# A vision-transformer tower on eight cores: the turned activations cut at feature 128 instead of feature 96

## The chip, the cores and the metric

The kernel runs on the 8 NeuronCores of one Trainium2 chip. Each core gets its own 4 of the 32 images and a full copy of all weights, and the cores never talk to each other. The metric is device time in microseconds (us) of the slowest core. TensorE (called PE in the profile, its weight loads PEld) multiplies matrices, VectorE (DVE) and ScalarE (ACT) work on vectors, GpSimd (POOL) does small vector work, and SyncE (SP) only starts transfers (DMAs).

## The reference, cut to what matters

A token has D = 192 features, an image has 37 tokens. All arithmetic is in fp32. The two layers that the change touches are the first mixture of experts and the second attention:

```
h = tokens(x)
h = h + latent_attention(layernorm(h))
# first mixture: 8 experts, all are computed, a gate picks two per token
y = layernorm(h)
gate = top2(softmax(gelu(y @ w1 + b1) @ w2 + b2))
z = gelu(y @ down_w[e] + down_b[e])          # 192 -> 256 for each e
h = h + layernorm2(y + sum_e gate_e * (z @ up_w[e]))
# second attention: one product "w" is query, key and value at once
w = layernorm(h) @ w_qkv                       # 192 -> 768
h = h + (weights from the squares of w, applied to w) @ w_out + b_out
h = h + second_mixture(layernorm(h))          # 8 experts and a shared one
```

## The kernel before, in words

One core holds 4 images x 37 tokens = 148 tokens, in two pairs of images (p = 0 and 1) of 74 tokens. After each of the four layer norms the activations lie with tokens on partitions; PE turns them (`turn_pe`, line 286), so that features lie on partitions, and ACT or DVE copies the turned tile out of PSUM (`turned_out`, line 307). A product over 192 features doesn't fit the 128 rows of PE, so it is made of two. For the first three layers the features are cut in halves of 96 (`DH`): `product` (line 322) issues one matmul of features 0-95 and one of 96-191 into the same PSUM region. In fp32 one matmul is two records in the trace, so a product is four.

The last layer, the second mixture, is already cut another way: features 0-127 in one matmul (`hidden1_first`, line 351) and features 128-191 in a second one of 64 rows (`hidden1_last`, line 360), whose weights and activations lie on partitions 0-63 for one tile and on partitions 64-127 for the next, with the two tiles in different PSUM banks.

The order of the work on every engine is written out by hand, one straight list for each engine, with semaphores between them. Around the change:

- First mixture, PE (lines 957 to 990): turn both pairs, two warming matmuls, the router product (line 963), `hidden0(0)` (the two 128-wide tiles of expert 0, which is 8 records), the two logits matmuls (line 978), `hidden0(1)` to `hidden0(7)`, and then `down0`, which multiplies the activated tiles by the up weights (line 989), pair 0 first.
- ACT applies Gelu to one tile at a time (line 498), as soon as an expert's two tiles are done, and puts the gate's tanh behind the fourth tile (line 502). DVE works out the gates from the logits (lines 652 to 675) and adds up the experts (line 683).
- Second attention, PE (lines 1025 to 1045): turn pair 0, `w(0)` (6 tiles, line 996), nine warming matmuls, turn pair 1, the first half of `w(1)`, the token logits of pair 0, the second half of `w(1)`, and the rest of the attention. ACT squares and copies a pair's six tiles from one bank (line 507).
- `keep_warm` (line 383) issues matmuls on zeros, a fixed number at fixed places.
- `plain` (line 184) is an extra semaphore instruction that is put between a wait and the instruction that the wait is for: at every `bn_stats` and `bn_aggr` of the norms on DVE, ahead of every turn on PE, and at four other places.
- SP starts all loads of weights in one list (lines 395 to 424), in the order in which they are needed. The down weights of the first mixture come in 4 DMAs whose rows are contiguous for 4 KB, `w_qkv` in one DMA with rows of 6 KB.

Of the kernel before, what the change touches and what calls it, by code (L numbers as in the profile page):

```python
# [71 lines left out]
NDN0 = 4  # L72
# [7 lines left out]
def body(nc, a, ctx):  # L80
# [33 lines left out]
    w1 = sb("w_router0", [DH, 2, 96])  # L114
    dn0 = sb("w_ffn0_down", [DH, T0, 2, 128])
    up0 = sb("w_ffn0_up", [128, T0, D])
    qkv = sb("w_qkv", [DH, QJ, 2, 128])
# [17 lines left out]
    xt = [sb("turned%d" % k, [DH, 2, NT]) for k in range(FFN1)]  # L135
# [46 lines left out]
    wait_taken = sem("wait_taken")  # L182

    def plain(eng):

        eng.sem_inc(wait_taken, 1)
# [5 lines left out]
    dn0_in, up0_in = [sem("ffn0_down%d_in" % k) for k in range(NDN0)], sem("ffn0_up_in")  # L192
# [38 lines left out]
    TURN_B = {ATT0: (2, 3), FFN0: (7, 0), ATT1: (2, 3), FFN1: (4, 7)}  # L231
# [20 lines left out]

    def bank(b, q=128, n=512, at=0):
        return banks[0:q, b, at:at + n]
# [8 lines left out]
    def norm_stats(dve, s, p, src, ready, n):  # L263
        dve.wait_ge(ready, n)
        plain(dve)
        dve.bn_stats(stats[:, s, p, 0:6], src[:, p, :]).then_inc(st[p], 1)

    def norm_mean(dve, s, p):
        dve.wait_ge(st[p], s + 1)
        plain(dve)  # L270
# [15 lines left out]
    def turn_pe(pe, k, p):  # L286
        pe.wait_ge(xns[p], k + 1)
        plain(pe)
        for i in range(2):
            mm = pe.transpose(bank(TURN_B[k][p], DH, RT, RT * i), xn[k][:, p, DH * i:DH * (i + 1)], ident[0:RT, 0:RT])  # L290
        mm.then_inc(turned[p], 1)

    def turn_parts(pe, p):

        pe.wait_ge(xns[p], FFN1 + 1)
        plain(pe)
# [10 lines left out]
    def turned_out(eng, k, p, copy):  # L307

        eng.wait_ge(turned[p], k + 1)
        copy(xt[k][:, :, pair(p)], bank(TURN_B[k][p], DH, 2 * RT).rearrange("q (i n) -> q i n", i=2)).then_inc(xt_out[p], 1)  # L310
# [29 lines left out]

    def probs_out(eng, p, copy):
# [4 lines left out]
        copy(own[:, :, 0:4:3, :], probs.rearrange("q i g n -> q g i n")).then_inc(p_out[p], 1)  # L346

# [42 lines left out]
    GATE0_AT, GATES_TURN_AT, GATES_OUT_AT = 3, 2, 0  # L390

    with nc.Block() as block:
        @block.sync
        def _(sp):
# [11 lines left out]
            sp.dma_start(w1[:].rearrange("q s n -> q (s n)"), a["w_router0"]).then_inc(w1_in, 16)  # L406
# [7 lines left out]
            sp.dma_start(qkv[:].rearrange("q j s n -> q (j s n)"), a["w_qkv"]).then_inc(qkv_in, 16)  # L414
# [54 lines left out]
        def _(act):  # L469
# [26 lines left out]
            for t in range(T0):  # L496
# [674 lines left out]
```

## Time and profile before

| what | value |
|---|---|
| median of 3 runs | 105.21 us (104.19 to 117.92) |
| the profiled execution | 104.51 us |
| its span on the slowest core (core 7) | 102.6 us |
| spans of the eight cores | 101.1 to 102.6 us |
| PE busy | 95.8 us, 93% of the span |
| weight loads busy | 72.8 us, 71% |
| DVE, ACT, POOL busy | 54%, 23%, 10% |
| the chain that ended last, by engine | PE 77%, DVE 7%, DMA 7% |
| its costliest line | line 325, the matmuls of `product`, 14% |
| granted TensorE clock | 0.998 of the full 2.4 GHz on core 7 |

The busy share of PE is an average and holds warming matmuls (22.1 us of it), so it doesn't say where the time is to be had. The chain that ended last does: it is followed back from the last instruction, at each step to what released it, and a stretch in which it runs through one engine without a gap is a stretch which that engine sets. Behind the span lie 1.9 us of the execution that the trace of the core doesn't hold.

### The profile page before, as it was taken

The page shows a single profiled execution, that of the slowest core. Times are in us where ns is not written, and L with a number is a line of the kernel's source. Part 1 is how long each engine was busy: PE and PEld are TensorE (multiplying, and loading weights), DVE is VectorE, ACT ScalarE, POOL GpSimd, SP SyncE. Part 2 cuts the span into 40 slices and gives each one's busy share as a digit, 9 for nine tenths or more (in the row PEclk, how much of TensorE's full clock was granted, in tenths as well). Part 3 has the DMA queues.
Part 4 walks back from the last instruction along what each step waited for, and adds up shares of the span by engine and source line. Part 5 has one row for each costly group of instructions (what it writes and reads, how often), then busy time and mean ns, then how long its engine had stood idle before and what let it go on. Part 6 is the DMA issues. An engine that isn't in the chain of part 4 may idle for free.

```text
span 102.6 us, 1871 instructions; the slowest of 8 cores (101.1 to 102.6 us)
## 1 busy us (share of the span) xinstructions
PE 95.8 (93%) x719; PEld 72.8 (71%) x719; DVE 54.9 (54%) x193; ACT 23.8 (23%) x56; POOL 9.9 (10%) x21
## 2 busy tenths in 40 slices
PE   5996879999999999999999999999999999999970
PEld 1275235887639999888594776576449999999950
DVE  5301585475850841668877046977438042799240
ACT  5000026224413567400103150700100150060100
POOL 0000136000152000002422200001210000000000
PEclk9999999999999999999999999999999999999999
DMA  2989999999999999999996000000000036000001
GB/s 55 221 226 265 233 241 265 275 374 212 192 360 193 228 238 177 222 240 175 249 289 259 17 3 0 0 6 0 0 3 0 2 87 185 0 0 0 0 0 44
DMA packets 5578, 14.20 MB, mean 138 GB/s; under 512 B 849, under 2 KB 1752, under 8 KB 5314
## 3 DMA queue, kind: packets, MB, share of 16 engines
q1 hardware_dynamic: 5470, 14.03, 56.3%
q8 instruction: 5, 0.08, 0.4%
q10 hardware_dynamic: 100, 0.06, 0.2%
q14 instruction: 3, 0.02, 0.1%
HBM read 13.97 MB, written 0.12 MB: 137 GB/s over the span
## 4 chain that ended last, share of the span: by engine, by line
PE 77%; DVE 7%; DMA 7%; SPq 3%; issue 2%; POOL 1%; DVEq 0%
PE banks L325 14%; PE banks L387 11%; PE banks L989 10%; PE banks L358 9%; DMA const<-in_const 7%; PE banks L365 5%; PE banks L371 5%; PE banks L1018 4%; PE banks L1011 3%; PE banks L378 2%; PE banks L907 2%; PE banks L945 2%; PE banks L927 2%; PE banks L917 1%; SPq L400 1%
## 5 line engine op out<-in xcount | busy, mean ns | idle before, releaser
L387 PE MATMUL banks<-zeros_to_keep_warm 128*1 128x512 bf16 x81 | 22.1, 403 | 1.4 <-DVE zeros_to_keep_warm L544 1.2
L387 PEld LDWEIGHTS banks<-zeros_to_keep_warm 128*1 128x1 bf16 x81 | 5.6, 85 | 10.2 <-issue 2.2
L275 POOL TENSOR_TENSOR rstd<-mean_var,minus_half 74x1 f32<-74x1 f32 x10 | 5.6, 556 | 60.4 <-DVE mean_var L271 60.3
L989 PE MATMUL banks<-w_ffn_up,hidden 128*74 128x192 f32 x64 | 10.8, 326 | 0.0
L989 PEld LDWEIGHTS banks<-w_ffn_up,hidden 128*74 128x74 f32 x64 | 9.2, 145 | 1.4 <-issue 0.3
L358 PE MATMUL banks<-turned_parts,w_gate_up_first 128*128 128x148 f32 x72 | 9.8, 293 | 0.0
L358 PEld LDWEIGHTS banks<-turned_parts,w_gate_up_first 128*128 128x128 f32 x72 | 9.2, 190 | 0.2 <-issue 0.2
L325 PE MATMUL banks<-turned,w_ffn_down 96*128 96x148 f32 x64 | 8.5, 290 | 0.0
L325 PEld LDWEIGHTS banks<-turned,w_ffn_down 96*128 96x128 f32 x64 | 8.2, 190 | 0.0
L313 ACT ACTIVATE turned<-banks 96x148 f32<-96x148 f32 x5 | 1.5, 293 | 25.5 <-PE banks L290 25.5
L339 DVE TENSOR_TENSOR hidden<-hidden,gates_spread 128x148 f32<-128x148 f32 (+1 forms) x22 | 5.9, 307 | 2.6 <-DMA gates_spread<-gate_rows 2.3
L683 DVE SCALAR_TENSOR_TENSOR mixture<-banks,gate_steps,mixture 74x192 f32<-74x192 f32 x14 | 5.8, 412 | 2.1 <-PE banks L989 1.7
L325 PEld LDWEIGHTS banks<-turned,w_qkv 96*128 96x128 f32 x48 | 5.6, 191 | 0.9 <-issue 0.4
L498 ACT ACTIVATE hidden<-banks,pack 128x148 f32<-128x148 f32 x16 | 5.3, 383 | 3.2 <-PE banks L325 3.2
L325 PE MATMUL banks<-turned,w_qkv 96*128 96x74 f32 x48 | 6.0, 278 | 0.0
L890 PE MATMUL banks<-w_tok,shared_by_attentions 128*74 128x192 f32 x24 | 5.2, 374 | 0.8 <-DMA w_tok<-in_w_tok 0.8
L829 DVE TENSOR_TENSOR hidden<-hidden,banks 128x444 f32<-128x444 f32 x6 | 3.7, 614 | 4.0 <-ACT hidden L526 3.7
L890 PEld LDWEIGHTS banks<-w_tok,shared_by_attentions 128*74 128x74 f32 x24 | 3.9, 170 | 2.7 <-DMA w_tok<-in_w_tok 2.1
L526 ACT ACTIVATE hidden<-banks 128x444 f32<-128x444 f32 x6 | 3.3, 542 | 8.2 <-PE banks L365 8.2
L365 PE MATMUL banks<-turned_parts,w_gate_up_last 64*128 64x148 f32 x72 | 5.1, 292 | 0.0
L371 PE MATMUL banks<-hidden,w_ffn_down 128*128 128x148 f32 x36 | 4.9, 294 | 0.0
L365 PEld LDWEIGHTS banks<-turned_parts,w_gate_up_last 64*128 64x128 f32 x72 | 4.6, 187 | 0.3 <-issue 0.3
(159 smaller groups left out, 118.1 us busy)
## 6 DMA issues: line engine op xcount, KB each, us to landing
w_gate_up_first<-in_w_gate_up SPq DMA_DIRECT2D x3, 768.0 KB, 18.9
w_gate_up_last<-in_w_gate_up SPq DMA_DIRECT2D x6, 384.0 KB, 20.0
w_ffn_down<-in_w_ffn_down SPq DMA_DIRECT2D x1, 1728.0 KB, 21.4
w_ffn_down<-in_w_ffn_down SPq DMA_DIRECT2D x4, 384.0 KB, 10.0
w_ffn_up<-in_w_ffn_up SPq DMA_DIRECT2D x1, 1536.0 KB, 16.2
gates_spread<-gate_rows SPq DMA_DIRECT2D x1, 666.0 KB, 5.8
w_tok<-in_w_tok SPq DMA_DIRECT2D x2, 288.0 KB, 5.0
w_qkv<-in_w_qkv SPq DMA_DIRECT2D x1, 576.0 KB, 18.1
```

What stands on the lines that cost most here:

```text
L275: pool.tensor_tensor(rstd[:, s, p:p + 1], mv[:, s, p, 1:2], mhalf[:], ALU.pow).then_inc(rs[p], 1)
L325: mm = pe.matmul(out, w[:, i], xt[k][:, i, t], start=(i == 0), stop=(i == 1))
L339: dve.tensor_tensor(z[q0:q1, t], z[q0:q1, t], gb[q0:q1, e], ALU.mult).then_inc(zg1, 1)
L358: pe.matmul(hidden1_tile(b, s, k), gu_a[:, BT * b + s, k], xp[:, 0], start=(s == 0), stop=False)
L365: mm = pe.matmul(hidden1_tile(b, s, k), gu_b[half, BT * b + s, k], xp[half, 1], start=False, stop=(s == BT - 1))
L371: mm = pe.matmul(bank(OUT1_B[0], n=NT), dn1[:, t, 0:128], z[:, t], start=(t == 0), stop=(t == T1 - 1))
L387: pe.matmul(bank(b, 1), warm[:, 0:1], warm[:], start=True, stop=True)
L498: act.activation(z[:, t], bank(HID0_B[t // 2 % 3], n=NT, at=NT * (t % 2)), ACT.Gelu, bias=pack[:, K_DB + t:K_DB + t + 1]).then_inc(act0, 1)
L683: dve.scalar_tensor_tensor(y0[:, p], bank(OUT0_B[n % 4], RT, D), pr[:, p, e:e + 1], y0[:, p] if e else xn[FFN0][:, p], ALU.mult, ALU.add). ...
L890: mm = pe.matmul(bank(TOK_B[p], RT, D), x[:, c, pair(p)], wt[:, c], start=(c == 0), stop=(c == KP - 1))
L989: mm = pe.matmul(bank(OUT0_B[n % 4], RT, D), z[:, 2 * e + i, pair(p)], up0[:, 2 * e + i], start=(i == 0), stop=(i == 1))
L1018: mm = pe.matmul(bank(O_B[p], RT, D), ctx1[:, p, j], wo[:, j], start=(j == 0), stop=(j == QJ - 1))
```

## The change

Four things are changed together.

1. For the first mixture and the second attention the turned activations hold features 0-127 in part 0 and features 64-191 in part 1, so features 128-191 lie on partitions 64-127 of part 1, and features 0-63 on partitions 0-63 of it. Even tiles take features 0-127 in one matmul of 128 rows, and 128-191 in one of 64 rows on partitions 64-127. Odd tiles take features 64-191 in one matmul of 128 rows, and features 0-63 in one of 64 rows on partitions 0-63.
2. All matmuls of 128 rows come first, then the ones of 64 rows, even and odd tiles in turn, the two in different PSUM banks. In the first mixture that holds for all 16 tiles: the Gelus begin when the 64-row matmuls of the first six tiles are done. In the second attention it holds for a pair's six tiles, which now lie in two banks. The banks are dealt out anew to make room, and ACT's tanh goes ahead of all Gelus.
3. The weights are loaded in the new layout by more DMAs, in rows of 512 bytes: 6 for the down weights (96 x 8 rows and so on, 3,072 rows in all), 6 for `w_qkv` (1,152 rows), 3 for the router's weights.
4. All `plain` instructions are taken away; a wait is carried by the instruction that it is for.

```
-    HID0_B, OUT0_B = (3, 4, 5), (6, 7, 0, 1)
-    W_B, L_B, PI_B, O_B = (4, 5), (6, 7), (0, 1), (2, 3)
+    HID0_B, OUT0_B = ((3, 4), (5, 6), (7, 0)), (1, 2, 3, 4)
+    W_B, L_B, PI_B, O_B = (6, 3), (1, 2), (0, 5), (2, 1)
+    FREE0_B = 0
...
     def norm_stats(dve, s, p, src, ready, n):
         dve.wait_ge(ready, n)
-        plain(dve)
         dve.bn_stats(stats[:, s, p, 0:6], src[:, p, :]).then_inc(st[p], 1)
...
     def turn_pe(pe, k, p):
         pe.wait_ge(xns[p], k + 1)
-        plain(pe)
+        q, f = (DH, DH) if k == ATT0 else (128, 64)
         for i in range(2):
-            mm = pe.transpose(bank(TURN_B[k][p], DH, RT, RT * i), xn[k][:, p, DH * i:DH * (i + 1)], ident[0:RT, 0:RT])
+            mm = pe.transpose(bank(TURN_B[k][p], q, RT, RT * i), xn[k][:, p, f * i:f * i + q], ident[0:RT, 0:RT])
...
+    def shifted_in(sp, whole, rest, src, s):
+
+        w = src.rearrange("q (t s n) -> q t s n", s=2, n=128)
+        low = 128 - DH
+        sp.dma_start(whole[0:DH, 0::2], w[:, 0::2, 0]).then_inc(s, 16)
+        sp.dma_start(whole[DH:128, 0::2], w[0:low, 0::2, 1]).then_inc(s, 16)
+        sp.dma_start(whole[0:low, 1::2], w[64:DH, 1::2, 0]).then_inc(s, 16)
+        sp.dma_start(whole[low:128, 1::2], w[:, 1::2, 1]).then_inc(s, 16)
+        sp.dma_start(rest[64:128], w[low:DH, 0::2, 1]).then_inc(s, 16)
+        sp.dma_start(rest[0:64], w[0:64, 1::2, 0]).then_inc(s, 16)
+
+    def rest_half(t):
+
+        return slice(64 - 64 * (t % 2), 128 - 64 * (t % 2))
...
-            for k in range(NDN0):
-                n = T0 // NDN0
-                sp.dma_start(dn0[:, n * k:n * (k + 1)].rearrange("q t s n -> q (t s n)"),
-                             a["w_ffn0_down"][:, 256 * n * k:256 * n * (k + 1)]).then_inc(dn0_in[k], 16)
+            shifted_in(sp, dn0_a, dn0_b, a["w_ffn0_down"], dn0_in)
...
-            for t in range(T0):
-                act.wait_ge(hid0, t // 2 + 1)
-                act.activation(z[:, t], bank(HID0_B[t // 2 % 3], n=NT, at=NT * (t % 2)), ACT.Gelu,
-                               bias=pack[:, K_DB + t:K_DB + t + 1]).then_inc(act0, 1)
-                if t == GATE0_AT:
-                    act.wait_ge(gd[0], 1)
-                    act.activation(rt[:, 8, :, 0:8], rt[:, 1, :, 0:8], ACT.Tanh, scale=0.5).then_inc(ge[0], 1)
+            act.wait_ge(gd[0], 1)
+            act.activation(rt[:, 8, :, 0:8], rt[:, 1, :, 0:8], ACT.Tanh, scale=0.5).then_inc(ge[0], 1)
+            for k, (e0, e1) in enumerate(E0_PARTS):
+                act.wait_ge(hid0, k + 1)
+                for t in range(2 * e0, 2 * e1):
+                    act.activation(z[:, t], hidden0_tile(t), ACT.Gelu, bias=pack[:, K_DB + t:K_DB + t + 1]).then_inc(act0, 1)
...
-            product(pe, bank(R_B, 96, NT), w1, FFN0).then_inc(r_done, 1)
...
+            pe.matmul(bank(R_B, 96, NT), w1[:, 0], xt[FFN0][:, 0], start=True, stop=False)
+            pe.matmul(bank(R_B, 96, NT), w1[64:128, 1], xt[FFN0][64:128, 1], start=False, stop=True).then_inc(r_done, 1)
...
+                pe.matmul(hidden0_tile(t), dn0_a[:, t], xt[FFN0][:, t % 2], start=(t % 6 < 2), stop=False)
...
+                    mm = pe.matmul(hidden0_tile(t), dn0_b[half, t // 2], xt[FFN0][half, 1 - t % 2], start=False, stop=(t >= 2 * e1 - 2))
...
+            pe.wait_ge(dn0_in, 96)
...
+                    pe.matmul(w_tile(p, j), qkv_a[:, j], xt[ATT1][:, j % 2, pair(p)], start=(j < 2), stop=False)
...
+                    mm = pe.matmul(w_tile(p, j), qkv_b[half, j // 2], xt[ATT1][half, 1 - j % 2, pair(p)], start=False, stop=(j >= QJ - 2))
...
-            w(1, range(0, QJ // 2))
+            keep_warm(pe, FREE0_B, WARM["turn2"])
+            w_first(1)
             token_logits(0)
-            w(1, range(QJ // 2, QJ))
+            w_last(1)
```

How it moves the work on PE in the first mixture. Before (`turned` is the turned activations, `hidden` the activated tiles, 128x148 the shape of the output; line 978 is the logits):

```order
L325 MATMUL banks<-turned,w_router 96x148 x2
L325 MATMUL banks<-turned,w_ffn_down 128x148 x4
L978 MATMUL banks<-pack,router_hidden 74x8 x2
L325 MATMUL banks<-turned,w_ffn_down 128x148 x28
L989 MATMUL banks<-w_ffn_up,hidden 74x192 x32
```

And now, with line 988 for the matmuls of 128 rows, line 995 for those of 64, and line 1017 for what was line 989:

```order
L983 MATMUL banks<-turned,w_router 96x148
L984 MATMUL banks<-turned,w_router 96x148
L988 MATMUL banks<-turned,w_ffn_down 128x148 x2
L1004 MATMUL banks<-pack,router_hidden 74x8 x2
L988 MATMUL banks<-turned,w_ffn_down 128x148 x14
L995 MATMUL banks<-turned,w_ffn_down 128x148 x16
L1017 MATMUL banks<-w_ffn_up,hidden 74x192 x32
```

The number of matmuls is the same, 32; two instead of four stand ahead of the logits, and the sixteen of 64 rows are gathered at the end.

On PE in the second attention, before (line 1004 is the token logits, line 1011 spreads the token weights, line 387 are warming matmuls):

```order
L290 MATMUL banks<-const,normed 96x74 x2
L387 MATMUL banks<-zeros_to_keep_warm 1x512 x2
L325 MATMUL banks<-turned,w_qkv 128x74 x6
L1004 MATMUL banks<-shared_by_attentions,head_selectors 32x37 x12
L325 MATMUL banks<-turned,w_qkv 128x74 x6
L387 MATMUL banks<-zeros_to_keep_warm 1x512 x2
L1011 MATMUL banks<-token_weights,head_spread 128x76 x6
```

And now:

```order
L294 MATMUL banks<-const,normed 128x74 x2
L410 MATMUL banks<-zeros_to_keep_warm 1x512 x2
L1028 MATMUL banks<-turned,w_qkv 128x74 x6
L1041 MATMUL banks<-shared_by_attentions,head_selectors 32x37 x12
L1034 MATMUL banks<-turned,w_qkv 128x74 x6
L410 MATMUL banks<-zeros_to_keep_warm 1x512 x2
L1048 MATMUL banks<-token_weights,head_spread 128x76 x6
```

This is pair 1. What stood as three whole tiles on either side of the token logits is now all 128-row matmuls ahead of them and all 64-row ones behind; the numbers of matmuls and of warming matmuls stay.

On SP, the list of loads from the router's weights to `w_qkv`, before:

```order
L406 DMA w_router<-in_w_router 96x192
L408 DMA rows<-in_rows 64x768
L408 DMA rows<-in_rows 10x768
L411 DMA w_ffn_down<-in_w_ffn_down 96x1024 x4
L413 DMA w_ffn_up<-in_w_ffn_up 128x3072
L414 DMA w_qkv<-in_w_qkv 96x1536
```

And now the part of it that loads the down weights:

```order
L360 DMA w_ffn_down<-in_w_ffn_down 96x8x128
L361 DMA w_ffn_down<-in_w_ffn_down 32x8x128
L362 DMA w_ffn_down<-in_w_ffn_down 32x8x128
L363 DMA w_ffn_down<-in_w_ffn_down 96x8x128
L364 DMA w_ffn_down<-in_w_ffn_down 64x8x128
L365 DMA w_ffn_down<-in_w_ffn_down 64x8x128
```

The place in the list is the same; two DMAs more for the router's weights stand ahead of it, two more are in it, and `w_qkv` behind it has become six of the same kind.

## Rows read from the trace of the kernel before

**Rows 1.** Chain that ended last, first mixture; columns: start us, us, what.

```profile
31.01 1.69 PE banks L325 x12
32.70 0.21 PE banks L978 x4
32.91 7.15 PE banks L325 x56
40.06 9.10 PE banks L989 x56
```

**Rows 2.** Chain that ended last, second attention up to the spread token weights.

```profile
51.31 2.83 PE banks L325 x24
54.14 2.03 PE banks L387 x9
56.17 0.27 PE banks L290 x2
...
58.98 1.49 PE banks L325 x12
60.47 0.52 PE banks L387 x2
```

**Rows 3.** Chain that ended last, first norm, second norm's warming, and last norm.

```profile
11.07 0.36 DVE h L562
...
11.46 0.02 DVEq L186
11.48 0.09 issue
...
26.96 2.90 PE banks L387 x13
...
72.37 0.24 issue
72.61 0.26 PE banks L297
```

**Rows 4.** Chain that ended last, second mixture: 64-row matmuls, then 128-row ones.

```profile
81.67 2.47 PE banks L365 x36
84.14 4.73 PE banks L358 x36
```

**Rows 5.** Timeline of weight loads there; columns: start us, us, engine, line, what, idle before.

```profile
81.60 2.31 PEld L365 LDWEIGHTS banks<-turned_parts,w_gate_up_last 64*128 64x128 f32 x36 [0.15 <-issue]
```

**Rows 6.** Timeline of ACT, first mixture: router's Gelu and the last two tiles.

```profile
31.80 0.38 ACT L495 ACTIVATE router_hidden<-banks,pack 96x148 f32<-96x148 f32 x1 [1.34 <-PE banks L325]
...
40.10 0.66 ACT L498 ACTIVATE hidden<-banks,pack 128x148 f32<-128x148 f32 x2 [0.35 <-PE banks L325]
```

**Rows 7.** Timeline of DVE: the gates' last step, then two results that PE needs.

```profile
36.66 0.17 DVE L675 TENSOR_TENSOR gate_steps<-gate_steps 74x16 f32<-74x16 f32 x1
...
55.48 0.37 DVE L280 TENSOR_SCALAR normed<-h,mean_var,rstd 74x192 f32<-74x192 f32 x1
...
60.19 0.15 DVE L731 SCALAR_TENSOR_TENSOR token_weights<-token_sums,const 64x2 f32<-64x2 f32 x1
```

**Rows 8.** Line 411, the four DMAs of the down weights: issue and landing.

```profile
L411 SPq DMA_DIRECT2D w_ffn_down<-in_w_ffn_down x4: 391/423/488, 8.7 to 10.2; - x4
...
DMA to landing us min/median/max: 8.3/10.0/11.3
```

**Rows 9.** The page, DMA queues: packets, MB, share of 16 engines' span.

```profile
q1 hardware_dynamic: 5470, 14.03, 56.3%
...
q10 hardware_dynamic: 100, 0.06, 0.2%
```

**Rows 10.** Timeline of POOL and of SP's queue around the loads.

```profile
10.62 0.80 SPq L413 DMA_DIRECT2D w_ffn_up<-in_w_ffn_up  x1
...
15.27 1.13 POOL L446 TENSOR_TENSOR h<-h,rows 74x192 f32<-74x192 f32 x2 [1.62 <-DMA rows<-in_rows]
```

**Rows 11.** Line 413, the DMA of the up weights: landing.

```profile
DMA to landing us min/median/max: 16.2/16.2/16.2
```

More of the change, by code:

```diff
@@ L71 @@
 NTW = 2
-NDN0 = 4
+E0_PARTS = ((0, 3), (3, 6), (6, 8))
 def tower(nc, a):
@@ L113, in body @@
     hset = sb("head_sums", [128, 2, RK])
-    w1 = sb("w_router0", [DH, 2, 96])
-    dn0 = sb("w_ffn0_down", [DH, T0, 2, 128])
+    w1 = sb("w_router0", [128, 2, 96])
+    dn0_a = sb("w_ffn0_down_128", [128, T0, 128])
+    dn0_b = sb("w_ffn0_down_64", [128, T0 // 2, 128])
     up0 = sb("w_ffn0_up", [128, T0, D])
-    qkv = sb("w_qkv", [DH, QJ, 2, 128])
+    qkv_a = sb("w_qkv_128", [128, QJ, 128])
+    qkv_b = sb("w_qkv_64", [128, QJ // 2, 128])
     wo = sb("w_att1_out", [128, QJ, D])
@@ L134, in body @@
     xn = [sb("normed%d" % k, [RT, NP, D]) for k in range(NS)]
-    xt = [sb("turned%d" % k, [DH, 2, NT]) for k in range(FFN1)]
+    xt = [sb("turned%d" % k, [DH if k == ATT0 else 128, 2, NT]) for k in range(FFN1)]
     xp = sb("turned_parts", [128, 2, NT])
@@ L191, in body @@
     maps_in, att0_in, val_in, w1_in = sem("head_maps_in"), sem("att0_basis_in"), sem("att0_value_in"), sem("router0_in")
-    dn0_in, up0_in = [sem("ffn0_down%d_in" % k) for k in range(NDN0)], sem("ffn0_up_in")
+    dn0_in, up0_in = sem("ffn0_down_in"), sem("ffn0_up_in")
     qkv_in, wo_in, rw_in = sem("qkv_in"), sem("att1_out_in"), sem("router1_in")
@@ L251, in tiles, with in_pairs, w_banks @@
         return bank(b, n=QJ * c).rearrange("q (j c) -> q j c", j=QJ)
+    def in_pairs(v):
+        return v.rearrange("q (j s) c -> q s j c", s=2)
+    def w_banks(p):
+        return banks[:, W_B[p]:W_B[p] + 2, 0:QJ // 2 * RT].rearrange("q s (j c) -> q s j c", c=RT)
     def bank(b, q=128, n=512, at=0):
@@ L309, in turned_out @@
         eng.wait_ge(turned[p], k + 1)
-        copy(xt[k][:, :, pair(p)], bank(TURN_B[k][p], DH, 2 * RT).rearrange("q (i n) -> q i n", i=2)).then_inc(xt_out[p], 1)
+        q = DH if k == ATT0 else 128
+        copy(xt[k][:, :, pair(p)], bank(TURN_B[k][p], q, 2 * RT).rearrange("q (i n) -> q i n", i=2)).then_inc(xt_out[p], 1)
     def turned_act(act, k, p):
@@ L339, in gated, with hidden0_tile @@
             dve.tensor_tensor(z[q0:q1, t], z[q0:q1, t], gb[q0:q1, e], ALU.mult).then_inc(zg1, 1)
+    def hidden0_tile(t):
+        return bank(HID0_B[t // 6][t % 2], n=NT, at=NT * (t % 6 // 2))
     def probs_out(eng, p, copy):
@@ L506, in squares @@
                 act.wait_ge(w_done, p + 1)
-                act.activation(sq[:, p], tiles(W_B[p]), ACT.Square).then_inc(w_sq, 1)
-                act.activation(ws[:, p], tiles(W_B[p]), ACT.Copy).then_inc(w_out, 1)
+                act.activation(in_pairs(sq[:, p]), w_banks(p), ACT.Square).then_inc(w_sq, 1)
+                act.activation(in_pairs(ws[:, p]), w_banks(p), ACT.Copy).then_inc(w_out, 1)
             def token_exp(p):
@@ L979, in _ @@
             mm.then_inc(lg[0], 1)
-            for e in range(1, E0):
-                hidden0(e)
+            for t in range(2, T0):
+                hidden0_first(t)
+            for k in range(len(E0_PARTS)):
+                hidden0_last(k)
             pe.wait_ge(up0_in, 16)
@@ L990, in down0, with w_tile, w_first, w_last @@
                 mm.then_inc(dn0_done, 1)
-            def w(p, tiles_of=range(QJ)):
+            def w_tile(p, j):
+                return bank(W_B[p] + j % 2, n=RT, at=RT * (j // 2))
+            def w_first(p):
                 pe.wait_ge(xt_out[p], ATT1 + 1)
-                for j in tiles_of:
-                    mm = product(pe, bank(W_B[p], n=RT, at=RT * j), qkv[:, j], ATT1, pair(p))
-                if j == QJ - 1:
-                    mm.then_inc(w_done, 1)
+                for j in range(QJ):
+                    pe.matmul(w_tile(p, j), qkv_a[:, j], xt[ATT1][:, j % 2, pair(p)], start=(j < 2), stop=False)
+            def w_last(p):
+                for j in range(QJ):
+                    half = rest_half(j)
+                    mm = pe.matmul(w_tile(p, j), qkv_b[half, j // 2], xt[ATT1][half, 1 - j % 2, pair(p)], start=False, stop=(j >= QJ - 2))
+                mm.then_inc(w_done, 1)
             def token_logits(p):
```

53 lines of the change are left out of this document (24 added, 29 removed).

## The prediction

> **What bounds the kernel now.** I read the chain of waits first. In the stretches that change, it runs through PE without a gap: in the first mixture from the router product at 31.01 us to the up products, which start at 40.06 [rows 1]; in the second attention from the six tiles of pair 0 at 51.31 over nine warming matmuls to the turn of pair 1 at 56.17, and on through pair 1's tiles to 60.99 (60.47 + 0.52) [rows 2]. The reader is to see in those rows that each start is the start before plus its length. So a microsecond less of PE there is a microsecond less of the kernel, as long as nothing else becomes late. Then I looked at the one place where the kernel already does what the change wants to do elsewhere, the second mixture [rows 4, 5], for prices; at ACT and DVE for what may become late [rows 6, 7]; and at the queues, since the weights are loaded in other pieces [rows 8 to 11].
>
> **Prices.** A record of a 96-row product in the first mixture costs 7.15 / 56 = 0.128 us [rows 1], in the second attention, with 74 columns instead of 148, 2.83 / 24 = 0.118 [rows 2]: half the columns are hardly cheaper there, so the weight load sets that pace. Records of 64 rows, taken in turn from the two halves of the array, cost 2.47 / 36 = 0.069 [rows 4], and their weight loads 2.31 / 36 = 0.064 [rows 5]; so loads pair up too, and I use 0.064 at 74 columns. The 36 records of 128 rows behind them cost 4.73 / 36 = 0.131 [rows 4], which is 36 x (0.131 - 0.128) = 0.13 us more than the same number at the first mixture's pace; and ahead of the first 64-row record the weight loads stand still for 0.15 [rows 5]. I take 0.15 for a change into 64-row work and 0.13 for a change back.
>
> The Trainium skill, "TensorEngine Tiling (Array Packing)", Key Properties, has a rule that speaks against this change: changing the tiling mode drains the engine. The two gaps agree with it, and by a reading that left such changes free the sum below would come out about 0.8 us better.
>
> **First mixture on PE.** Before: 40.06 - 31.01 = 9.05 us [rows 1]. After, step by step:
> - Router: four records as before, 4 x 0.128 = 0.51, but the second matmul has 64 rows and no partner, so one change in and one back: 0.28. Together 0.79.
> - Two tiles' 128-row matmuls, 4 x 0.128 = 0.51, where eight records stood ahead of the logits. They no longer cover the router's Gelu: it began 0.23 after the router product (31.01 + 4 of 12 records of 1.69, that is 31.57, to 31.80) and took 0.38 [rows 1, 6]. With some 0.15 to PE the logits can start 0.76 after the router, and PE gets there after 0.51: a wait of 0.25.
> - Logits 0.21 [rows 1]. The other 14 tiles, 28 x 0.128 = 3.58. All sixteen 64-row matmuls, 32 x 0.069 = 2.20, the change into them being in that price. The change back 0.13.
>
> Sum 7.67, so 1.4 us are gained. Without the wait and the changes, and with 0.064 a record, it would be 2.1; with a wait of 0.4 and changes at double price 1.0.
>
> What may become late: ACT. Its Gelus now begin behind the first 12 of the 32 64-row records, which is some 1.4 us ahead of the up products. Two Gelus take 0.66 with 0.38 for one [rows 6], so one each 0.28, 4.5 us for sixteen. The up products of an expert take 9.10 / 14 = 0.65 [rows 1] and need two more Gelus, 0.56. ACT starts ahead and is faster: no wait. The gates are ready at 36.83 [rows 7], some 4 us behind the logits, which are then 0.3 us earlier; the first sum of experts can't start before about 39.4. The tanh, now ahead of the Gelus, finds ACT idle. These edits cost nothing; the Gelus' cover is ACT's lead of one expert.
>
> **Second attention.** `w(0)`: 2.83 becomes 12 x 0.118 + 12 x 0.064 + 0.28 = 2.47, a gain of 0.4; with free changes 0.65; with loads that don't pair at 74 columns a loss of 0.3. What is late next is the turn of pair 1, which waits for nine warming matmuls (2.03) on PE and on DVE for the norm, done at 55.85 against a turn at 56.17 [rows 2, 7]. DVE's order has the sums of squares of `w(0)` ahead of that norm, and these come earlier by the same 0.4; the norms there lose four extra semaphore instructions. So DVE keeps its distance and the gain is whole: 0.4.
>
> `w(1)`: twice 1.49 becomes 1.42 + 0.77 + 0.13, as the token logits between its halves changed the tiling before, too: 0.65. It is capped: the spread of pair 0's token weights needs them from DVE, done at 60.34 [rows 7], against a start at 60.99, and the logits of pair 0 themselves move by only 0.07. I take 0.55. Behind it the whole chain of pair 1 starts at the earlier end of `w(1)`. ACT reads the six tiles from two banks in one instruction of the same size: 0.
>
> **The waits without an extra instruction.** On DVE such an instruction shows as 0.02 of DVE's queue and 0.09 of issue ahead of `bn_stats` [rows 3]: 0.1 each. At the first norm four lie on the chain; pair 1's rstd on POOL can't follow all the way: 0.2. At the second norm PE's 13 warming matmuls end at 29.86 [rows 3] and the norm not much later: 0.05. At the last norm PE waited 0.24 for DVE ahead of the turn [rows 3], and two lie there: 0.2. Together 0.45, between 0.1 and 0.7. Elsewhere they are beside PE's work. The turns are 128 wide instead of 96, for at most 0.05 in all.
>
> **The loads.** The down weights are 3,072 pieces of 512 bytes instead of 384 rows of 4 KB, 192 for each of 16 engines. Before, the last of them landed at about 10.2 + 11.3 = 21.5 [rows 8], and PE needs them at 31.5 [rows 1]. Nothing in the trace shows 512-byte pieces under load. From below: queue 10's packets of 600 bytes took 0.2% of 16 x 102.6 us / 100 = 33 ns each; from above: queue 1's, 2.6 KB in the mean, 56.3% x 16 x 102.6 / 5470 = 169 ns [rows 9]. By bytes queue 1 gives 34 ns. I take 40 to 50, next to the lower row, since its size is the nearer one. The transfer starts at about 15.4, behind the rows which POOL awaited until 15.27 [rows 10]. At 50 ns it ends at 25.0: no wait up to (31.5 - 15.4) / 192 = 84 ns. The up weights land at 10.62 + 16.2 = 26.8 [rows 10, 11], and could be 11 us late. The two more DMAs for the router push the rows for POOL back by about 1 us; POOL is done with them by some 17.4, and the sums that need them come with the second norm, which PE waits out from 26.96 on [rows 3, 10]. Later loads have more slack still. So 0, with the upper row kept as a rival.
>
> The Trainium skill, "DMA: Bandwidth & Descriptors", Why small descriptors are slow, counts three cycles of overhead per piece beside one for every 32 bytes: 19 for 16, an estimate of 1.1 us more for these weights, which is no wait either. No row here shows it.
>
> **Sum.** 1.4 + 0.4 + 0.55 + 0.45 = 2.8, less up to 0.05 for wider turns. The profiled execution took 104.51 (span 102.6), so 101.7. The median of the runs shown is 105.21 and the lowest 104.19, so the profiled execution lies between them and the sum stands against a usual run.
>
> **Rivals.**
> - *The weights come late* (slower). Against it are 10 us of slack; for it, that no row has the price. From 84 ns a piece on, PE waits ahead of the first tile; at 98 ns the wait has eaten 2.8 us; at 169 ns it is 15.4 + 32.4 - 31.5 = 16.3, and the time 118. Chance 0.06.
> - *The 64-row matmuls don't pair here*, as even tiles use the upper half first and their inputs come from one tensor. Then 32 records cost 0.128 and the `w` ones 0.118: 1.9 + 0.65 + 0.65 lost, and changes on top; about 104.5. The second mixture, with the same alternation of halves and banks, speaks against it. Chance 0.07.
> - *DVE becomes the bound in the second attention*: the turn of pair 1 waits for the norm and the gain of `w(0)` is lost, and half of that of `w(1)`: 102.4. The distance was only 0.32 [rows 2, 7]. Chance 0.13.
> - *The waits cost the same without the extra instruction*, since the time is the semaphore's: 102.1. Speaking for it: the issue of 0.09 may be the wait's own. Chance 0.1.
> - *Forecast*: 0.64.
>
> **Numbers.** The best ends of all terms give 2.1 + 0.65 + 0.6 + 0.7 = 4.05, so 100.5; the worst ends 1.0 - 0.3 + 0 + 0.1 = 0.8, so 103.7. They won't all meet; with half a microsecond for the runs' own spread on the lower side the range is 100.0 to 103.4. What a measurement of this kernel tells from no change is about 2%, 2.1 us, so faster means under 103.1. The forecast's own range lies in that but for its upper end: faster 0.57 of 0.64; DVE 0.09 of 0.13; waits 0.08 of 0.1: 0.74. Same: the rest of these, 0.13, pairing 0.06 and the weights 0.01: 0.20. Slower: weights 0.05 and pairing 0.01: 0.06.
>
> **What would show it.** In the profile of the changed kernel: 32 64-row records in 2.0 to 2.3 us, and up products starting 7.2 to 7.9 after the router; a wait of PE for the router's Gelu ahead of the logits; ACT's Gelus 1 us or more ahead of the up products; `w(0)` in 2.2 to 2.6 and the turn of pair 1 right behind the warming matmuls; no wait of PE for a DMA behind 20 us, down weights landed by 26. Wrong would make it: a DMA as the releaser of the first tile, 64-row records at 0.12, or DVE as the releaser of the turn of pair 1.

## The result, and the profile after

The changed kernel took 112.31 us (111.99 to 115.43, 4 runs), the kernel before 105.26 beside it (104.19 to 117.92): ratio 1.0696, 95% interval 1.0590 to 1.0802. I had forecast 101.7. The profiled execution took 112.3, span 109.9. First the page: TensorE's granted clock in tenths, and the DMA engines' busy share, in 40 slices of 2.75 us. In the kernel before, the first row held a 9 in every slice.

```profile
PEclk9999999999999888888888888888888888888886
DMA  3989999999999999999950000000000150000001
```

The chain through the first mixture, to be laid beside [rows 1] (start us, us, what; L983 and L984 are the router, L988 the 128-row matmuls, L1004 the logits, L995 the 64-row ones, L1017 the up products):

```profile
30.19 0.44 PE banks L983 x2
30.62 0.42 PE banks L984 x2
31.04 0.70 PE banks L988 x4
31.74 0.33 PE banks L1004 x4
32.07 3.62 PE banks L988 x28
35.69 2.51 PE banks L995 x32
38.21 12.76 PE banks L1017 x64
```

Up to the up products the change gains 1.03 us (8.02 instead of 9.05), where 1.4 were forecast; 0.3 of the difference is in the 64-row matmuls, during which the clock falls (2.51 here, 2.21 at a clock of 1.00 in E9). The up products are the same instructions as before, yet cost 12.76 / 64 = 0.199 us instead of 9.10 / 56 = 0.163. The windows of the same core say why (stretch, then its length and the busy time of PE, PEld, DVE, ACT and POOL with their instructions, granted clock, DMA share, GB/s):

```profile
34.00:36.00 2.00, 2.00 (x20) 1.85 (x20) 1.64 (x10) 0.00 (x0) 0.00 (x0) 1.00 1.05 214
36.00:38.00 2.00, 2.00 (x32) 1.96 (x28) 0.00 (x0) 1.26 (x5) 0.00 (x0) 0.84 1.08 210
38.00:40.00 2.00, 2.00 (x14) 1.60 (x11) 0.43 (x2) 2.00 (x9) 0.00 (x0) 0.81 1.06 258
```

The granted clock goes from 1.00 to 0.81 of 2.4 GHz, which is neither of the engine's two levels of 1.2 and 2.4, while the 64-row matmuls run, and stays there as long as PE works. In half-microsecond windows all eight cores fall between 35.0 and 37.0 us, 0.7 to 1.6 us behind their first 64-row matmul. What takes some 63 us from there on at full clock (E9, below) takes 73; the chain is PE's as before, and PE is slower.

Two things have to be kept apart from here on: what the change does to the chain at a clock of 1.00, and when the clock falls. The second turned out to depend on the chip, which the first eight experiments did not yet know. In what follows A to E are the five chips that the experiments ran on; which chip the result above is from is not recorded. "Pairs fallen" counts neighbouring cores (0 and 1, 2 and 3, 4 and 5, 6 and 7) with a mean clock below 0.9, four to an execution, over all executions; the ratios leave the disturbed ones out.

### The profile page after: what moved, and what is told of

Same layout as the page of the kernel before. It is cut to its first block, busy times and chain, and to the rows that moved or that the text cites. A ratio compares the mean times of both kernels' runs of the same rounds, so it can differ in the third digit from the quotient of the medians.

```text
span 109.9 us, 1849 instructions; the slowest of 8 cores (108.6 to 109.9 us)
## 1 busy us (share of the span) xinstructions
PE 104.7 (95%) x719; PEld 78.7 (72%) x719; DVE 55.0 (50%) x193; ACT 23.1 (21%) x56; POOL 9.8 (9%) x21
## 4 chain that ended last, share of the span: by engine, by line
PE 91%; DMA 4%; DVE 1%; issue 0%; SPq 0%
PE banks L410 17%; PE banks L1017 12%; PE banks L381 10%; PE banks L910 5%; PE banks L388 5%; PE banks L394 5%; PE banks L1055 5%; PE banks L988 4%; DMA w_tok<-in_w_tok 4%; PE banks L1028 3%; PE banks L1048 3%; PE banks L401 3%; PE banks L995 2%; PE banks L927 2%; PE banks L965 2%; PE banks L1034 2%
## 5 line engine op out<-in xcount | busy, mean ns | idle before, releaser
L410 PE MATMUL banks<-zeros_to_keep_warm 128*1 128x512 bf16 x81 | 23.9, 430 | 1.2 <-DVE zeros_to_keep_warm L566 1.2
L1017 PE MATMUL banks<-w_ffn_up,hidden 128*74 128x192 f32 x64 | 12.8, 372 | 0.0
L1017 PEld LDWEIGHTS banks<-w_ffn_up,hidden 128*74 128x74 f32 x64 | 10.6, 167 | 2.0 <-issue 0.2
L381 PE MATMUL banks<-turned_parts,w_gate_up_first 128*128 128x148 f32 x72 | 11.7, 330 | 0.0
L381 PEld LDWEIGHTS banks<-turned_parts,w_gate_up_first 128*128 128x128 f32 x72 | 11.1, 222 | 0.2 <-issue 0.2
L317 ACT ACTIVATE turned<-banks 128x148 f32<-128x148 f32 (+1 forms) x5 | 1.5, 294 | 25.4 <-PE banks L294 25.4
L394 PEld LDWEIGHTS banks<-hidden,w_ffn_down 128*128 128x128 f32 x36 | 5.5, 222 | 0.2 <-issue 0.2
L1055 PE MATMUL banks<-w_att_out,shared_by_attentions 128*74 128x192 f32 x24 | 5.2, 376 | 0.0
L1055 PEld LDWEIGHTS banks<-w_att_out,shared_by_attentions 128*74 128x74 f32 x24 | 3.8, 166 | 1.2 <-DVE shared_by_attentions L783 0.5
L988 PE MATMUL banks<-turned,w_ffn_down 128*128 128x148 f32 x32 | 4.5, 295 | 0.0
```

Source lines behind the costliest of these rows:

```text
L381: pe.matmul(hidden1_tile(b, s, k), gu_a[:, BT * b + s, k], xp[:, 0], start=(s == 0), stop=False)
L394: mm = pe.matmul(bank(OUT1_B[0], n=NT), dn1[:, t, 0:128], z[:, t], start=(t == 0), stop=(t == T1 - 1))
L410: pe.matmul(bank(b, 1), warm[:, 0:1], warm[:], start=True, stop=True)
L988: pe.matmul(hidden0_tile(t), dn0_a[:, t], xt[FFN0][:, t % 2], start=(t % 6 < 2), stop=False)
L1017: mm = pe.matmul(bank(OUT0_B[n % 4], RT, D), z[:, 2 * e + i, pair(p)], up0[:, 2 * e + i], start=(i == 0), stop=(i == 1))
L1055: mm = pe.matmul(bank(O_B[p], RT, D), ctx1[:, p, j], wo[:, j], start=(j == 0), stop=(j == QJ - 1))
```

## Experiments

**E1, the halves not in turn** (chip A). In each part, all even tiles' 64-row matmuls, then all odd ones.

```diff
-                for t in range(2 * e0, 2 * e1):
+                for t in (*range(2 * e0, 2 * e1, 2), *range(2 * e0 + 1, 2 * e1, 2)):
```

> The changed kernel, but the 64-row matmuls of the first mixture go even tiles first, then odd ones, so that neighbours use the same half of the array and don't pair; nothing else differs. Theory P (the granted clock falls because pairs of 64-row matmuls, both halves of the array at work on different tiles, follow dense 128-row ones): clock 1.00 to the end, the 32 records at 0.128 instead of 0.078 us, so 2.0 us more than the changed kernel would take at full clock (about 101.6), that is 103.6. Rival D (the fuller 128-row matmuls bring the fall, the pairs only stand where it comes): clock falls to 0.81 as in the changed kernel, 113 to 114. Rival W (the second attention's pairs or the missing extra instructions bring it): falls too.

101.84 (ratio to before 0.9757, 0.9701 to 0.9812), clock 1.00. The chain:

```profile
35.41 2.57 PE banks L995 x32
```

0.080 us a record, far from 0.128: the matmuls still overlap well in this order, so the edit did not undo the pairing it was made to undo. One execution took 115.79, with cores 4 and 5 at 0.82 to 0.83 in the mean. With 1.00 up to the fall and 0.81 from there on, an estimate from the mean, that is a fall at about 7 to 10 us, ahead of anything that the change touches. Cores 6 and 7 had 0.88 and 0.90, which by the same working is a fall at some 42 and 47 us, behind the 64-row matmuls.

**E2, the second attention and the carried waits alone** (A). The first mixture, its loads and its turns as before; only the `ATT1` turn is 128 wide, and the banks are moved to fit.

```diff
-HID0_B, OUT0_B = ((3, 4), (5, 6), (7, 0)), (1, 2, 3, 4)
+HID0_B, OUT0_B = (5, 6, 7), (3, 4, 1, 2)
-q, f = (DH, DH) if k == ATT0 else (128, 64)
+q, f = (128, 64) if k == ATT1 else (DH, DH)
```

> First mixture as before (two halves of 96 rows, loads as before), second attention and the carried waits as in the changed kernel. Theories P and D: clock 1.00, as the second attention's 74-column pairs are paced by their weight loads; the gains there as predicted, 0.4 + 0.55 + 0.45 = 1.4, so about 103.2 against a usual 104.6 of the kernel before. Rival W: the clock falls at the second attention's pairs, near 52 us, and the rest takes 1.15 to 1.2 times as long: about 112.

102.05 against 104.01, ratio 0.9771 (0.9711 to 0.9832): 1.96 us by the medians and at least 1.75 by the interval, where 1.4 were expected. Its chain, beside [rows 1] and [rows 2] (L1005 the up products, L1016 the 128-row matmuls of `w`, L1022 the 64-row ones):

```profile
39.50 10.40 PE banks L1005 x64
...
50.56 1.49 PE banks L1016 x12
52.05 0.82 PE banks L1022 x12
...
54.90 0.28 PE banks L293 x2
...
58.93 0.16 DVE token_weights L748
59.09 0.04 issue
59.13 1.56 PE banks L1036 x12
```

`w(0)` takes 2.31. From the turn of pair 1 to the spread it is 59.13 - 54.90 = 4.23, before it was 60.99 - 56.17 = 4.82, and now DVE's `token_weights` releases the spread: the cap that the prediction named.

**E3, loads held** (A). The second mixture's loads start when the first mixture's 64-row matmuls are done.

```diff
+            sp.wait_ge(hid0, len(E0_PARTS))
             split = a["w_gate_up"].rearrange("r (q w n) -> r q w n", q=NQ, w=3)
```

> The changed kernel, but SP starts the loads of the second mixture's weights only when the first mixture's 64-row matmuls are done, so that no transfer runs beside them. Theory L (the pairs bring the fall only beside loads at 200 GB/s, since the second mixture's pairs in the kernel before had no loads beside them and kept the clock at 1.00): clock 1.00, and about 101.6, as 8.5 MB at 240 GB/s from 38 us end at 74, ahead of 77. Theory P without loads: the clock falls to 0.81 near 36 us as in the changed kernel, 112 or a little more.

101.36, ratio 0.9707 (0.9641 to 0.9773); the 64-row stretch has no loads beside it and a clock of 1.00:

```profile
38.00:40.00 2.00, 2.00 (x32) 1.88 (x32) 0.36 (x2) 0.80 (x3) 0.00 (x0) 1.00 0.04 8
```

**E4, zero weights in the 64-row matmuls** (A).

```diff
+    dn0[128:, 0::2] = 0
+    dn0[0:64, 1::2] = 0
```

> The changed kernel with the weights of the first mixture's 64-row matmuls (features 128-191 of even tiles, 0-63 of odd ones) fed as zeros: the output is another one, every instruction and transfer is the same. If the fall comes from what the array draws, which hangs on the data: clock 1.00 and 101.6. If it comes from how the instructions follow on each other, whatever their data: the clock falls near 36 us as in the changed kernel, 112.

101.47, ratio 0.9725 (0.9670 to 0.9780), clock 1.00 with the loads beside it. I took E1, E3 and E4 for three cures of the fall. None of the four runs had the changed kernel beside it on its chip, and E9 shows what that was worth.

**E5, the carried waits alone** (B). The kernel before without the extra semaphore instructions.

```diff
-        eng.sem_inc(wait_taken, 1)
...
-        plain(dve)
```

> The kernel before, with the extra semaphore instruction behind its waits left out and nothing else changed. If the price of the prediction holds (0.1 us for each of them on the chain: 0.2 at the first norm, 0.05 at the second, 0.2 at the last), the time is 0.45 us below the kernel before, that is about 103.6 where the kernel before takes 104.0 to 104.1. If the time is the semaphore's own and not the extra instruction's, it is the same within 0.1. The clock plays no part here: 1.00 by every theory.

103.57 against 103.98, ratio 0.9954 (0.9919 to 0.9989): 0.41 us, 0.45 expected. At the last norm, where PE waited 0.24 [rows 3], the chain now has

```profile
71.20 0.06 issue
71.26 0.26 PE banks L287
```

**E6, loads beside the second mixture of the kernel before** (B).

```diff
+            act.dma_start(up0[:].rearrange("q t n -> q (t n)"), a["w_ffn0_up"]).then_inc(again_in, 16)
```

and three more of the kind, 4.3 MB together.

> The kernel before, with four transfers added on ACT's queue behind the last norm: the first mixture's weights, the w weights and the attention's output weights, 4.3 MB which nobody reads again. They run beside the second mixture, whose 64-row matmuls kept the granted clock of 1.00 in the kernel before, with the queues nearly empty. Theory L (64-row matmuls in turn on the two halves, beside loads at 200 GB/s or more, draw the clock down): the granted clock goes to 0.81 some 1 to 2 us behind the first 64-row group at about 81 us, and the second mixture takes 1 to 3 us longer. Rival F (it is something of the first mixture alone, such as its place behind the long row of warming matmuls, or its 28 matmuls of 128 rows ahead): the clock stays at 1.00. The gates' two small transfers share the queues with the loads, so the time may be 1 to 4 us longer for that reason by either theory; only the clock tells them apart.

Windows of core 0, then of core 3:

```profile
78.00:80.00 2.00, 2.00 (x18) 1.78 (x17) 0.00 (x0) 0.28 (x1) 0.00 (x0) 0.93 1.00 229
80.00:82.00 2.00, 2.00 (x27) 2.00 (x28) 0.20 (x1) 0.54 (x1) 0.00 (x0) 0.81 0.97 221
...
78.00:80.00 2.00, 2.00 (x19) 1.81 (x19) 0.00 (x0) 0.28 (x1) 0.00 (x0) 1.00 1.03 233
80.00:82.00 2.00, 2.00 (x33) 2.00 (x34) 0.47 (x1) 0.83 (x2) 0.00 (x0) 1.00 1.04 246
```

Cores 0 and 1 fall at about 79.3 and 79.5, some 0.7 and 1.4 us ahead of their first 64-row matmul there; the other six run through the 64-row group beside full loads at 1.00. So on this chip loads and 64-row pairs together are not enough. Nor are the 64-row matmuls needed: on cores 0 and 1 none of that section's had begun when the clock fell. The kernel before does this by itself now and then: on chip B two of its 17 executions (107.06 and 107.54), and one of E5's twelve (107.39), had one pair at 0.95 to 0.96, which by the same working is a fall at about 80 us. E6's one execution took 112.29, but 8.55 and 6.31 us of its chain are the gates' two transfers behind the added loads.

**E7, zeros on cores 0, 1 and 4 alone** (B). The same zeros as in E4.

```diff
+    for c in (0, 1, 4):
+        fed[c]["in_w_ffn0_down"] = zero
```

> The changed kernel; on cores 0, 1 and 4 the weights of the first mixture's 64-row matmuls are zero, so their output is another one, with the same instructions and loads. Die 0 has two cores left with the real weights, die 1 three. Theory O (each core's clock follows its own work): cores 2, 3, 5, 6 and 7 fall to 0.81 and cores 0, 1 and 4 keep 1.00. Theory D (the die as a whole falls by what its cores draw together; by the Trainium skill, TensorE: Matmul & The Clock Gate, Part 1, a third busy core is the point from which it does): die 0 keeps 1.00 on all four cores, die 1 falls to 0.81 on all four, core 4 with its zeros too, and the time is about 112, set by die 1. If three cores are not yet enough here, both dies keep 1.00 and the time is about 101.5.

101.38, ratio 0.9716 (0.9685 to 0.9748). No core fell at the first mixture, the three and two with real weights included. One execution (115.84) had all of die 1 at 0.82 to 0.83, from about 7 to 11 us on, again ahead of the change. It tells nothing apart.

**E8, by parts** (B). Each part's 64-row matmuls behind its own 128-row ones.

```diff
-            for t in range(2, T0):
-                hidden0_first(t)
             for k in range(len(E0_PARTS)):
+                for t in range(max(2, 2 * E0_PARTS[k][0]), 2 * E0_PARTS[k][1]):
+                    hidden0_first(t)
                 hidden0_last(k)
```

> The changed kernel, with each part's 64-row matmuls right behind the part's own 128-row ones: 12 and 12, 12 and 12, 8 and 8, instead of 32 and 32. The same products, loads and weights; two more changes into 64-row work and back, 0.56 us. Theory B (what counts is the unbroken row of 32 dense and 32 paired matmuls): the clock stays at 1.00 and the time is about 101.5 + 0.5 = 102. Theory S (what counts is the work of the stretch as a whole beside the loads): it falls to 0.81 as in the changed kernel, and the time is 111 to 113; since the first pairs then stand 2 us earlier, it falls earlier by as much.

102.28, ratio 0.9853 (0.9798 to 0.9907), clock 1.00.

**E9 to E11: the changed kernel again** (C), beside zero weights in its 128-row matmuls (E10) and beside the held loads (E11, the edit of E3).

> The changed kernel as it is, beside the experiments. What it showed (112.31, granted clock 0.87 in the mean, falling to 0.81 behind the first paired 64-row matmuls) was measured on its own; the experiments with a clock of 1.00 came in other sessions, on other chips. Theory P (the fall comes with this kernel, on any chip): 109.5 to 113, clock about 0.87 on all eight cores in most executions. Rival C (the fall belongs to that session or its chip, and the variants that kept the clock would have been matched by the changed kernel itself): about 101.5 here, 2.5 us under the kernel before, clock 1.00, and what the held loads and the zero weights seemed to show is nothing.

```diff
+    dn0[0:128, 0::2] = 0
+    dn0[64:, 1::2] = 0
```

> The changed kernel with zero weights in the first mixture's 128-row matmuls (another output), real ones in the 64-row pairs; same instructions and loads. Theory P (the pairs with real data beside the loads are enough): the clock falls to 0.81 as in the changed kernel and the time is 110 to 113. Theory S (what counts is the dense 128-row stretch and the pairs together): it stays at 1.00, the time is about 101.5. By rival C of the run of the changed kernel it is 101.5 too.

> The changed kernel with the second mixture's loads held until the first mixture's pairs are done, beside the changed kernel on the same chip. Theory P with the loads as a part of it: about 101.3 and clock 1.00 in nearly all executions, while the changed kernel takes 110 to 113. Rival C: the same time as the changed kernel, within 0.3.

The changed kernel itself took **100.98** against 103.63: ratio 0.9753 (0.9720 to 0.9787), clock 1.00, no pair fallen in six executions. E10 took 101.21 and E11 101.28, the same within their spread (one of E10's six executions took 106.71, with core 5 alone at 0.967). Rival C was right about this chip, and E1 to E4, E7 and E8 lose their meaning for the fall: on their chips the changed kernel itself was not run, and it may keep its clock there as it does here.

**E12 and E13: the changed kernel and the held loads** (D).

> The changed kernel a third time, beside the kernel before. It took 112.31 with a granted clock of 0.87 the first time and 100.98 with 1.00 the second time, the kernel before 105.26 and 103.63. Theory C (the fall belongs to a chip or its state at the time; elsewhere the changed kernel is 2.5 us faster): 100.7 to 101.7 with clock 1.00, or, if it meets such a chip again, 111 to 113 at 0.87, and then the kernel before has executions far above 104 too. Theory T (the changed kernel stands close to a limit and tips over by chance anywhere): a mixture of executions near 101 and near 112 among the runs of one chip.

> The changed kernel with the second mixture's loads held until the first mixture's 64-row matmuls are done, beside the changed kernel. Where the changed kernel keeps its clock: the same time within 0.4. Where it falls to 0.81: 101.3 at 1.00 if the loads beside the pairs are a part of the cause, 111 to 113 if they are not.

The changed kernel took 112.02 against 103.87, 1.078 times as long by the medians, with 23 of 32 pairs fallen; the kernel before had 1 of 44, in an execution of 118.82 and early (about 7 to 13 us). The profiled execution of E12, by core:

```profile
core 0: 98.5 us, clock 1.000
core 1: 98.6 us, clock 0.998
core 2: 98.5 us, clock 1.000
core 3: 98.1 us, clock 1.000
core 4: 109.1 us, clock 0.870
core 5: 108.7 us, clock 0.875
core 6: 108.6 us, clock 0.874
core 7: 109.6 us, clock 0.871
```

and the window in which it happens, on core 0 and on core 4, which do the same work on other images:

```profile
36.00:38.00 2.00, 2.00 (x22) 1.73 (x19) 0.38 (x1) 2.00 (x9) 0.00 (x0) 1.00 1.06 211
...
36.00:38.00 2.00, 2.00 (x23) 1.74 (x20) 0.00 (x0) 1.99 (x8) 0.00 (x0) 0.82 1.04 213
```

Here both dies are inside one execution: 98.5 us without the fall and 109 with it. In another execution cores 0 and 1 fell, 2 and 3 did not, 4 to 7 did. The held loads had 5 of 28 pairs fallen instead of 23 of 32. But one pair is enough to set the time, so 4 of its 7 executions still took 111 to 114; the others took 101.3 to 101.4.

**E14 to E16** (E): the changed kernel, by parts (the edit of E8), and zero weights in the 64-row matmuls (the edit of E4).

> The changed kernel a fourth time, as the measure for the two beside it. So far the cores fell to 0.81 in neighbouring pairs (0 and 1, 2 and 3, 4 and 5, 6 and 7): 16 of 16 pairs the first time, 0 of 24 on a second chip, 23 of 32 on a third, where the kernel before had 1 of 44. By theory K (each chip has its own distance to a limit, and the 64-row stretch of the changed kernel draws more than anything in the kernel before), this chip shows either nearly none or most pairs fallen in the changed kernel, and nearly none in the kernel before. By theory T (chance alike on all chips, about half the pairs fall), 8 to 14 of some 24.

> Each part's 64-row matmuls right behind its own 128-row ones (12 and 12, 12 and 12, 8 and 8), beside the changed kernel. If the changed kernel falls on this chip: theory B (the length of the unbroken 64-row stretch counts): less than a quarter of the pairs of cores fall, executions without one take about 101.8; theory S (the 64-row work as such counts): as many fall as in the changed kernel, 111 to 113. If the changed kernel does not fall here, 101.5 to 102.3 and nothing is told apart.

> Zero weights in the first mixture's 64-row matmuls (another output; same instructions and loads), beside the changed kernel. If the changed kernel falls on this chip: by theory K no pair of cores, or one, falls here, and the time is about 101.2; if instead the pattern of instructions counts and not the data, as many fall as in the changed kernel. If the changed kernel does not fall here, nothing is told apart.

101.39 against 104.26, ratio 0.9739 (0.9696 to 0.9783), no pair fallen; by parts 102.09, 0.9798 (0.9740 to 0.9857); zeros 101.50. Theory T falls: at E12's rate 0 of 24 would not come by chance. The zeros are left untested once more.

**E17 and E18: the changed kernel and by parts** (D again).

> The changed kernel a fifth time, as the measure for the one beside it. So far its neighbouring pairs of cores fell to 0.81 in 16 of 16, 0 of 24, 23 of 32 and 0 of 24 cases on four chips. By theory K (each chip has its own distance to a limit) again nearly none, with 101.0 to 101.4, or most, with 111 to 113.

> Each part's 64-row matmuls right behind its own 128-row ones, beside the changed kernel. If the changed kernel falls on this chip: theory B (the length of the unbroken 64-row stretch counts): less than a quarter of the pairs of cores fall, executions without one take about 102; theory S (the 64-row work as such counts): as many fall as in the changed kernel, 111 to 113. If the changed kernel does not fall here, 101.5 to 102.3 and nothing is told apart.

The changed kernel took 112.66 against 103.96, ratio 1.0827 (1.0768 to 1.0886), 22 of 24 pairs fallen; by parts 102.34, with 2 of 24. Its executions without a fallen pair, four of six, have the ratio 0.9796 (0.9745 to 0.9847); the other two took 111.8 and 112.2. What theory B said came out, and theory S is wrong: the same 64-row work, broken up, brings the fall far less often. But the row of 128-row matmuls ahead was broken up with it, so which of the two lengths counts is not told apart. Chip E was measured between the two times on D, so the hour alone does not set D and E apart. The chain by parts in the first mixture:

```profile
32.81 1.11 PE banks L988 x8
33.92 0.96 PE banks L995 x12
34.87 1.71 PE banks L988 x12
36.58 0.96 PE banks L995 x12
37.54 1.20 PE banks L988 x8
38.74 0.70 PE banks L995 x8
39.45 10.55 PE banks L1017 x64
```

The runs that had the changed kernel beside them (E10 and E16, with zero weights, had no pair fallen on C and E either):

| | kernel | median us | pairs fallen |
|---|---|---|---|
| first, chip not known | changed | 112.31 | 16 of 16 |
| C | changed / held / before | 100.98 / 101.28 / 103.63 | 0 of 24 / 0 of 24 / 0 of 44 |
| D, first time | changed / held / before | 112.02 / 111.17 / 103.87 | 23 of 32 / 5 of 28 / 1 of 44 |
| E | changed / by parts / before | 101.39 / 102.09 / 104.26 | 0 of 24 / 0 of 24 / 0 of 44 |
| D, second time | changed / by parts / before | 112.66 / 102.34 / 103.96 | 22 of 24 / 2 of 24 / 0 of 44 |

**What stays open.** Why chip D falls and C and E do not. Whether the data of the 64-row matmuls matter, as zeros were never run beside a changed kernel that fell. Why holding the loads and breaking the row up both help: a limit on what two neighbouring cores draw together would explain both, but no run measured a draw.

## Why the prediction was wrong

At a clock of 1.00 the sum can be checked term by term. The chain of E9, the changed kernel on chip C:

```profile
29.86 0.44 PE banks L983 x2
30.30 0.42 PE banks L984 x2
30.72 0.70 PE banks L988 x4
31.42 0.33 PE banks L1004 x4
31.74 3.62 PE banks L988 x28
35.37 2.21 PE banks L995 x32
37.58 10.55 PE banks L1017 x64
...
48.79 1.49 PE banks L1028 x12
50.28 0.82 PE banks L1034 x12
51.10 2.03 PE banks L410 x9
53.13 0.28 PE banks L294 x2
...
57.37 1.56 PE banks L1048 x12
```

- **First mixture**: 37.58 - 29.86 = 7.72, predicted 7.67; 1.33 gained, predicted 1.4. The 64-row records cost 0.069, as [rows 4] said. Router 0.86 for 0.79, the first tiles with PE's wait for the Gelu 0.70 for 0.76, logits 0.33 for 0.21. The change back of 0.13 is not in these 7.72: it stands in the up products, which take 10.55 here and 10.40 in E2 and E5, where the first mixture is as before. So the first mixture took 0.15 more than the 7.72 say, and its gain is 1.18. That the price came out is luck, as it was read from a wrong comparison: in the kernel before, 24 of those 128-row records with no 64-row one ahead cost 3.22 / 24 = 0.134 each, no less than the 0.131 behind the 64-row ones. The two ends given for this term are added up too narrow as well: the prices in the text make 2.2 and 0.8 of them, not 2.1 and 1.0.
- **ACT**: its Gelus start at 36.37, 1.2 us ahead of the up products, predicted 1.4. No wait.

```profile
36.37 2.85 ACT L524 ACTIVATE hidden<-banks,pack 128x148 f32<-128x148 f32 x10 [3.62 <-PE banks L995]
```

- **`w(0)`**: 2.31 for 2.47: the price was 0.16 too high, again the changes, and 0.52 was gained instead of 0.4. The turn of pair 1 follows right behind the warming matmuls, so DVE did not become the bound there.
- **`w(1)`**: turn to spread 57.37 - 53.13 = 4.24 for 4.82: 0.58 gained, predicted 0.55.
- **Waits**: 0.41 by E5 (0.11 to 0.84 by the interval), predicted 0.45. That the two agree is luck, as E5's chain has the gain in other places. The last norm gives 0.18 of the 0.2. The turns at the second norm give 0.24 where 0.05 was priced (0.39 in one piece, before 0.26 + 0.06 + 0.31). The up products, priced at nothing, give 0.20: before they took 9.10 + 1.49 = 10.59, with the weight loads idle for 0.31 just behind a sum of DVE's that ended at 49.02. The first norm, priced at 0.2, is not on E5's chain on any core.
- **Loads**: 0, as predicted. The only DMA that PE waits for is the first:

```profile
PE banks L910 <- DMA w_tok<-in_w_tok: 1.5, 2, 1.0
```

From the chain of the kernel before, for the up products and for the 128-row records of the second mixture:

```profile
49.16 1.49 PE banks L989 x8
...
76.76 3.22 PE banks L358 x24
```

Together 1.33 - 0.15 + 0.52 + 0.58 + 0.41 = 2.69, predicted 2.8; measured 2.65 on chip C and 2.87 on E.

**The step that failed** is the one under "What bounds the kernel now": that a microsecond less of PE is a microsecond less of the kernel as long as nothing else becomes late. It held one condition that I did not write down: that the granted clock of 1.00, at which every price was read, is also that of the changed kernel. Nothing was late; PE itself became slower, from 36 us to the end. On the chip of the result and on D that is a term of about +11 us (112.0 to 112.7 against 101.0 to 101.4), four times the sum. No rival held it, and the range ended at 103.4. The price of the 64-row records was taken from [rows 4], where the same alternation keeps the clock; but there the queues are nearly idle, and it stands at 81.7 us of 102.6, where a fall costs 3 to 4 us, as the executions of 107.1 to 107.5 in E6's paragraph show, instead of 11. Both differences could be read beforehand. So could the times shown: one of 117.92 beside 104.19 and 105.21 said that something can cost 13 us in the kernel before, and I set it aside.

The Trainium skill, "TensorE: Matmul & The Clock Gate", Part 1, tells of a limiter that takes a whole die to 13/16 of its clock once three of its cores run dense matmuls. The level agrees with the 0.81 here. The extent does not: in E12's executions two neighbours fell while the other two cores of their die, with the same work, kept 1.00, so the measurement decides for pairs of cores. Nor does the number of cores at work bring it by itself: the kernel before runs on all eight too, and had 1 pair fallen in 176 on C, D and E. That page was mine to weigh beforehand as a rival against the change, and I did not.

## What to carry to other kernels

A price read at full clock holds only at full clock. Where a change makes PE's work denser on all cores, put a fall of the granted clock among the rivals, priced from the place where the dense stretch stands to the end of the kernel; and where the fall is a matter of the chip, measure kernel and variant on one chip, or the variant gets the credit for the chip. Breaking the dense stretch up cost 0.8 us here (8.52 from the router to the up products in E18's chain against 7.72) and took the fallen pairs from 22 of 24 to 2: by parts is faster than the kernel before by 1.5 to 2% on the three chips that it ran on, but for two executions of six on D, and it is the version that I would keep.

## What the runs showed of the hardware

The clock fell by neighbouring pairs of cores, not by die: 45 of 56 pairs on chip D, 0 of 24 on each of C and E with the same kernel, and wherever one core of a pair had a mean below 0.9, its neighbour had one too. It came within 1.6 us of the first 64-row matmul in the profiled execution of the result, and did not recover in the 73 us that were left, although the loads ended at about 58 us. And 64-row matmuls whose order only changes the half once in a part still ran at 0.080 us a record (E1), not at the 0.128 of unpaired ones that I had expected.
